# Last two expert batches: the order of shared products, router, first-layer products and gates

### What does this kernel compute?

```python
# after causal attention out projection, residual and layer norm: x is (4, 512, 128)
scores = sigmoid(x @ router_w.T) + router_bias      # 8 experts
top2   = two largest of scores, weights normalised   # "gates", 0 for the other six
shared = (silu(x @ sw1) * (x @ sw3)) @ sw2           # 256 wide
routed = sum over e of gate[e] * (gelu(x @ ew1[e]) @ ew2[e])   # 128 wide each
out    = x_residual + mod * (shared + routed)
```

### Which lines change?

Pieces of batch 2 and 3 are ordered anew. `AHEAD` puts 2A and 2B on TensorE in step 32, in front of the sums of the last group. The experts 0 to 3 of E become two pieces, E (0, 1) and G (2, 3). A new piece R does the last batch's router exponential on ScalarE (with two table loads) between the third batch's experts 3 and 4, and the first part of its router chain on VectorE; the other two parts come behind the products of experts 4 and 6. A new piece H does all eight hidden products and gelus of batch 3 before its shared products and gates, into a new tile `eall` of eight buffers; its gated products are written in place there. The drain ends with step 37 instead of 41.

```diff
@@ -2046,6 +2046,7 @@
         rm = sb("rm", [P, 12, NT])
         comb = sb("comb", [P, NT, P])
         combT = sb("combT", [P, L])
+        eall = sb("eall", [P, NE, L])
         shs = sb("shs", [P, 2, L])
         shg = sb("shg", [P, 2, L])
@@ -2093,18 +2094,28 @@
         WO, MEAN, VAR, REFINE, ROUTER, CHAIN = 9, 10, 11, 12, 13, 14
-        PIECES = {17: "0A 0C 0B 0D 0E 0F", 25: "1A 1C 1B 1D 1E 1F", 33: "2A 2C", 34: "2B 2D", 36: "2E",
-                  37: "2F 3A 3B", 41: "3C 3D 3E 3F"}
-        END = 42
+        PIECES = {17: "0A 0C 0B 0D 0E 0G 0F", 25: "1A 1C 1B 1D 1E 1G 1F", 33: "2A 2C", 34: "2D", 36: "2E",
+                  37: "2G 3R 2F 3H 3A 3C 3D 3E 3G 3F"}
+        AHEAD = {32: "2A 2B"}
+        EXPERTS = {"E": (0, 1), "G": (2, 3), "F": (4, 5, 6, 7), "H": ()}
+        END = 38
         def job(k, after):
             b = (k - after) // (2 * NT)
             return b if (k - after) % (2 * NT) == 0 and 0 <= b < B else None
-        def pieces(k):
-            return [(int(x[0]), x[1]) for x in PIECES.get(k, "").split()]
+        def pieces(k, table=PIECES):
+            return [(int(x[0]), x[1]) for x in table.get(k, "").split()]
+        def hidden_at(b, e):
+            return (4 + NE) * b + (4 if b + 1 < B else 0) + e + 1
+        def shared_at(b, n):
+            return (4 + NE) * b + (0 if b + 1 < B else NE) + n + 1
         def sums(k):
@@ -2258,7 +2269,7 @@
                     router(b)
             def hidden(b, e):
-                if e >= 2:
+                if e >= 2 or b + 1 == B:
                     pe.wait_ge(eh_ready, NE * b + e - 1)
                 pe.matmul(PS[:, 4 + e % 2, :], ew1[:, e, :], hT[:, b % 2, :], start=True, stop=True).then_inc(eh_mm, 1)
@@ -2272,7 +2283,7 @@
             def expert_out(b, e):
                 pe.wait_ge(eg_ready, NE * b + e + 1)
-                pe.matmul(PS[:, BSIDE, :], ew2[:, e, :], eg[:, e % 2, :], start=False,
+                pe.matmul(PS[:, BSIDE, :], ew2[:, e, :], eg[:, e % 2, :] if b + 1 < B else eall[:, e, :], start=False,
                           stop=(e == NE - 1)).then_inc(ey_mm, 1)
             def piece(k, b, x):
@@ -2306,13 +2317,15 @@
                         pe.wait_ge(res_ready, b)
                     for m in range(2):
                         pe.matmul(PS[:, BSIDE, :], sw2[:, m, :], shg[:, m, :], start=(m == 0), stop=False)
-                if x in "EF":
-                    for e in range(0 if x == "E" else 4, 4 if x == "E" else NE):
-                        if e + 2 < NE:
-                            hidden(b, e + 2)
-                        expert_out(b, e)
-                        if e in (1, 3):
-                            gates(b, e // 2 + 2)
+                if x == "H":
+                    for e in range(NE):
+                        hidden(b, e)
+                for e in EXPERTS.get(x, ()):
+                    if e + 2 < NE and b + 1 < B:
+                        hidden(b, e + 2)
+                    expert_out(b, e)
+                    if e in (1, 3):
+                        gates(b, e // 2 + 2)
             def step(k):
                 main, js = 0 <= k < STEPS, k + LEAD
@@ -2326,11 +2339,14 @@
                     times_v(k - 1)
                 if js < STEPS:
                     query_scores(js, 1)
+                for b, x in pieces(k, AHEAD):
+                    piece(k, b, x)
                 if k >= NT and k % NT == 0 and k // NT - 1 < GROUPS:
                     group_sums(k // NT - 1)
                 feed(k)
                 for b, x in pieces(k):
-                    piece(k, b, x)
+                    if (b, x) not in pieces(k - 1, AHEAD):
+                        piece(k, b, x)
             step(-5)
@@ -2376,11 +2392,18 @@
                     act.wait_ge(st_mm, NT * (n - 1))
                 act.activation(nmT[:, n % 2, :], PS[:, BSIDE, :], ACT.Copy).then_inc(nm_out, 1)
+            def router_exps(b):
+                act.wait_ge(rt_mm, b + 1)
+                if b:
+                    act.wait_ge(routed, ROUTER_OPS * b)
+                act.activation(rse[:].rearrange("p i e -> p (i e)"), PS[:, side(b), 0:NT * NE], ACT.Exp,
+                               scale=-1.0).then_inc(rt_out, 1)
             def piece(b, x):
                 if x == "A":
                     silu_table(nc)
                     for m in range(2):
-                        act.wait_ge(eh_mm, (4 + NE) * b + m + 1)
+                        act.wait_ge(eh_mm, shared_at(b, m))
                         if b:
                             act.wait_ge(sh_ready, 2 * b)
                         act.activation(shs[:, m, :], PS[:, m, :], ACT.Silu).then_inc(sh_silu, 1)
@@ -2389,11 +2412,19 @@
                     if b:
                         act.wait_ge(cb_mm, 4 * b)
                     act.activation(combT[:], PS[:, side(b), :], ACT.Copy).then_inc(ct_out, 1)
-                if x in "EF":
+                if x == "R":
+                    exp_ln_table(nc)
+                    router_exps(b)
+                    gelu_table(nc)
+                if x == "H":
+                    for e in range(NE):
+                        act.wait_ge(eh_mm, hidden_at(b, e))
+                        act.activation(eall[:, e, :], PS[:, 4 + e % 2, :], ACT.Gelu).then_inc(eh_ready, 1)
+                if x in EXPERTS and b + 1 < B:
                     if x == "E":
                         gelu_table(nc)
-                    for e in range(0 if x == "E" else 4, 4 if x == "E" else NE):
-                        act.wait_ge(eh_mm, (4 + NE) * b + 4 + e + 1)
+                    for e in EXPERTS[x]:
+                        act.wait_ge(eh_mm, hidden_at(b, e))
                         if NE * b + e >= 2:
                             act.wait_ge(eg_ready, NE * b + e - 1)
                         act.activation(eh[:, e % 2, :], PS[:, 4 + e % 2, :], ACT.Gelu).then_inc(eh_ready, 1)
@@ -2407,14 +2438,8 @@
                         exp_ln_table(nc)
                     inputs.rstd(act, B + b, side(b))
                 b = job(k, CHAIN)
-                if b is not None:
-                    if b == B - 1:
-                        exp_ln_table(nc)
-                    act.wait_ge(rt_mm, b + 1)
-                    if b:
-                        act.wait_ge(routed, ROUTER_OPS * b)
-                    act.activation(rse[:].rearrange("p i e -> p (i e)"), PS[:, side(b), 0:NT * NE], ACT.Exp,
-                                   scale=-1.0).then_inc(rt_out, 1)
+                if b is not None and b + 1 < B:
+                    router_exps(b)
                 if 0 <= k < STEPS:
                     weigh(k)
                 if k % NT == NT - 1 and 0 <= k + 1 < STEPS:
@@ -2563,18 +2588,26 @@
                 if x == "A":
                     for m in range(2):
                         v.wait_ge(sh_silu, 2 * b + m + 1)
-                        v.wait_ge(eh_mm, (4 + NE) * b + m + 3)
+                        v.wait_ge(eh_mm, shared_at(b, m + 2))
                         if b:
                             v.wait_ge(ey_mm, NE * b)
                         v.tensor_tensor(shg[:, m, :], shs[:, m, :], PS[:, 2 + m, :], ALU.mult).then_inc(sh_ready, 1)
-                if x in "EF":
-                    for e in range(0 if x == "E" else 4, 4 if x == "E" else NE):
-                        v.wait_ge(eh_ready, NE * b + e + 1)
-                        v.wait_ge(cb_mm, 4 * b + e // 2 + 1)
+                if x == "R":
+                    routes[b] = route(b)
+                    next(routes[b])
+                for e in EXPERTS.get(x, ()):
+                    v.wait_ge(eh_ready, NE * b + e + 1)
+                    v.wait_ge(cb_mm, 4 * b + e // 2 + 1)
+                    if b + 1 < B:
                         if NE * b + e >= 2:
                             v.wait_ge(ey_mm, NE * b + e - 1)
                         v.tensor_tensor(eg[:, e % 2, :], eh[:, e % 2, :], PS[:, e % HQ, :], ALU.mult).then_inc(eg_ready, 1)
+                    else:
+                        v.tensor_tensor(eall[:, e, :], eall[:, e, :], PS[:, e % HQ, :], ALU.mult).then_inc(eg_ready, 1)
+                    if b == B - 2 and e in (4, 6):
+                        next(routes[B - 1])
                 if x == "F":
                     v.wait_ge(ey_mm, NE * (b + 1))
                     if b:
```

### What did one profiled run look like?

How to read it: one execution, slowest core, us unless ns; L and a number is a source line. 1 busy time by engine, 2 the same in 40 slices (tenths; PEclk the granted TensorE clock), 3 DMA queues, 4 the chain that set the end, 5 groups by cost and what they waited for, 6 DMA issues and landing times. The chain is left out here.

```text
span 2508.2 us, 84934 instructions
## 1 busy us (share of the span) xinstructions
PE 2321.3 (93%) x33704; PEld 1328.3 (53%) x33704; DVE 1833.1 (73%) x4080; ACT 1575.6 (63%) x3933; POOL 1137.4 (45%) x1303
## 2 busy tenths in 40 slices
PE   6998599999999999999999999999999998799977
PEld 2333266666666666666666666666666663333323
DVE  4566587888877888878888787888877885465653
ACT  4765377667777767777677777667777764144433
POOL 1222365555555555555555555555555551031220
PEclk8999799999999999999999999999999999799988
DMA  2001122222222322223222232222222220000000
GB/s 67 1 5 34 37 57 53 54 70 65 57 54 47 83 58 56 53 57 75 55 58 54 62 75 48 58 54 66 70 50 53 56 47 11 28 1 5 1 5 9
DMA packets 200551, 115.89 MB, mean 46 GB/s; under 512 B 31841, under 2 KB 191457, under 8 KB 199905
## 3 DMA queue, kind: packets, MB, share of 16 engines
q1 hardware_dynamic: 200160, 110.45, 18.6%
HBM read 23.22 MB, written 1.05 MB: 10 GB/s over the span
## 5 line engine op out<-in xcount | busy, mean ns | idle before, releaser
L1819 POOL TENSOR_TENSOR slab<-slab 128x512 f32<-128x512 f32 x384 | 487.3, 1269 | 479.2 <-DVE slab L1876 478.1
L1826 POOL TENSOR_TENSOR slab<-slab,rnc 128x512 f32<-128x512 f32 x384 | 412.2, 1073 | 57.5 <-POOL rnc L1823 1.2
L1414 PE MATMUL PS<-bc,wmod 128*128 128x512 f32 x768 | 394.9, 596 | 6.9 <-PEq L82 5.1
L1692 ACT ACTIVATE oT<-PS 128x256 f32<-128x256 f32 x384 | 147.8, 385 | 364.1 <-PE PS L1509 364.1
L1869 DVE TENSOR_TENSOR slab<-PS,rc 128x512 f32<-128x512 f32 x384 | 263.2, 686 | 113.8 <-ACT qksq L1657 110.3
L1435 PEld LDWEIGHTS PS<-vv,i_h1T 64*32 64x32 f32 x9216 | 128.5, 106 | 306.1 <-issue 303.0
L1876 DVE TENSOR_TENSOR slab<-PS,rs 128x256 f32<-128x256 f32 x768 | 285.9, 414 | 0.0
L1882 DVE TENSOR_REDUCE ssr<-qksq 128x8 f32<-128x512 f32 x384 | 259.1, 675 | 0.0
L1448 PE MATMUL PS<-ident,slab 128*128 128x128 f32 x1536 | 251.9, 286 | 1.8 <-DVE slab L1876 1.8
L1663 ACT ACTIVATE qkT<-PS 128x512 f32<-128x512 f32 x384 | 228.0, 594 | 19.3 <-PE PS L1448 18.6
L1459 PE MATMUL PS<-bc,wmod 128*128 128x256 f32 x768 | 229.9, 381 | 0.0
(11 more groups left out here) (263 smaller groups left out, 4504.0 us busy)
## 6 DMA issues: line engine op xcount, KB each, us to landing
vv<-vrow SPq DMA_DIRECT2D x768, 65.0 KB, 2.1
vv<-vrow SPq DMA_DIRECT2D x576, 32.5 KB, 1.9
bc<-in_wqkv SPq DMA_DIRECT2D x24, 384.0 KB, 3.6
wmod<-X SPq DMA_DIRECT2D x192, 32.0 KB, 1.9
fx<-XA SPq DMA_DIRECT2D x48, 128.0 KB, 2.7
vv<-vrow SPq DMA_DIRECT2D x192, 16.2 KB, 1.8
wog<-in_wo SPq DMA_DIRECT2D x24, 128.0 KB, 2.3
w<-in_w SPq DMA_DIRECT2D x6, 341.0 KB, 3.1
```

Of the source, the lines that this page charges most:

```text
L1414: pe.matmul(PS[:, BQK[u % 2], :], xst[:, tile, :], wqkv[:, g, 0:2 * GW], start=True, stop=True).then_inc(qk_mm, 1)
L1819: pool.tensor_tensor(qka[:, slot], qkc[:, slot], qks[:, slot], ALU.add).then_inc(add_done, 1)
L1826: pool.tensor_tensor(qkr[:, slot].rearrange("p a h d -> p (a h) d"), qka[:, slot].rearrange("p a h d -> p (a h) d"), rnc[:, slot].unsqueez ...
```

### What were the times without the change?

| what | value |
|---|---|
| time, median of 3 runs | 2517.42 us (2512.87 to 2521.26) |
| profiled execution, its own time | 2509.98 us |
| its span | 2508.2 us |
| mean granted TensorE clock | 0.971 |
| TensorE matmul busy | 2321.3 us (93%) |
| VectorE busy | 1833.1 us (73%) |
| ScalarE busy | 1575.6 us (63%) |
| GpSimd busy | 1137.4 us (45%) |

### What was expected?

The order on TensorE was taken to set the end of the last 80 us. Terms -5.7 + 1.0 - 9.9 = -14.6 us, less 1.1 for waits not seen, gave 2503.9 us, range 2498.5 to 2510.

### Faster or slower?

About level: a run takes 0.34% less time than it did.

| what | before | after |
|---|---|---|
| time, median | 2517.12 us (9 runs, 2511.77 to 2521.28) | 2508.37 us (9 runs, 2501.22 to 2510.80) |
| ratio | | 0.9966, 95% interval 0.9952 to 0.9979 |
| profiled execution, its own time | 2509.98 us | 2510.80 us |
| its span | 2508.2 us | 2509.0 us |
| mean granted TensorE clock | 0.971 | 0.969 |

The change makes the kernel 8.75 us faster by the medians (0.34% by the ratio of all runs), with an interval of about 5 to 12 us. The two profiled executions do not show it in their spans: that of before was shorter than any of its nine timed runs, that of after was the longest of its nine. So the traces must be compared by stretches, from an instruction that both have. The start of the last probability-times-value product is such a mark: behind it lies all that the change reorders.

A forecast was written before the change was run, and what follows sets the result against it.

The forecast's parts named there:

- the front: Up to the third batch's variance product: moved products keep TensorE busy, projection takes 1.98 us, variance starts 5.7 us earlier.
- the middle: Third batch's experts: router chain and table loads are covered except half of the third part, plus 1.0 us.
- the end: From the last batch's first product to its last: 23.5 us instead of 33.4, 9.9 us less.
- waits not seen: Allowance of 1.1 us taken off the summed gain of 14.6 us.
- The failed step: At the last output projection: TensorE kept busy ahead of the sums gives full clock, sums 1.06 us, projection 1.98 us.
- For a slow clock: Alternative for the variance product's earlier start: 3.5 us instead of 5.7 if the clock is slow.
- The 1.4 us: Last group's sums: the pieces moved ahead end 1.4 us after the sums could start.
- the router's third part: Ahead of product 7 of the third batch: 1.9 us of chain, covered only in half, plus 1.0 us.
- The way to no change: Router parts (5.8 us) and loads (2.8) in series, sums 1.4 us late: 2517.5 us; within 0.3% had chance 0.14.

### Why was the prediction right, and which terms were off?

I predicted 2503.9 us (2498.5 to 2510) with 0.83 on faster by over 0.3%. Measured were 2508.37 us, ratio 0.9966 (0.9952 to 0.9979), and in a second comparison of the same two kernels 2503.95 us, ratio 0.9951 (0.9935 to 0.9968). Forecast were 13.5 us of gain; measured were 8.75 us, and 12.3 us by the ratio of the second comparison. The first of these lies only just beyond 0.3%, and its interval reaches down to 0.21%. From the last probability-times-value product to the end the trace is 12.65 us shorter (79.14 to 66.49). In three stretches this is 4.8 us less in the front (up to the last variance product), 1.4 us more in the middle (up to the last residual add of the third batch) and 9.3 us less in the end. The forecast had 5.7 less, 1.0 more and 9.9 less, 14.6 in all, and then took off 1.1 us for waits not seen. No row stood behind that 1.1; without it the sum lies 2 us above what the trace shows, so the closeness of 13.5 to 12.65 is in part luck.

**The main cause is the last router chain.** Before, TensorE stood 4.87 us waiting for the 26 small VectorE operations that make the last batch's gates, and the granted clock behind the wait was 0.50 for 8 us. The end fell from 34.2 to 24.9 us, with no product fewer. The prediction said 9.9 us less; it was 9.3. By the rows the last batch takes 33.6 us before (its first product starts at 2470.93, not at 2471.1 as the prediction read it) and 24.3 after, not 23.5: the eight early hidden products took 7.2 us, not 6.9, and the outputs with their gates 9.5, not 9.0. The prediction also said that some of the end's slow rows would run at full speed, and they did: the shared output took 1.98 us instead of 3.78.

How the 9.3 us divide is shown by a run of the old kernel with five filler products in the wait, repeats of a product whose result is written again anyway: in its one trace the end fell by 4.2 us to 30.0, all of it clock, as nothing was moved. The remaining 5.1 us are, but for 0.2, the wait itself. The time of that run (2514.40 us, ratio 0.9991, 0.9979 to 1.0003) agrees with that but does not prove it. The Trainium skill, "TensorE: Matmul & The Clock Gate", Part 1, says of the array that "the default state is throttled, and activity releases the throttle"; the filler run agrees, 1.00 behind a busy wait where it was 0.50 behind an idle one.

What the prediction did not see is that the change does this twice. With the last hidden products put back behind the gates, in two buffers, the end was 24.89 us (time 2507.48 us, ratio 0.9957); with the router put back behind the third batch, and the eight hidden products early, it was 24.89 us too (2503.92 us, ratio 0.9946). A chain of 5.8 us fits under 7.2 us of hidden products, and equally between the experts before. Either the eight buffers or the router's new place could be left out, and no loss was seen.

**The front was mis-sized.** The prediction took 5.7 us from moving the third batch's shared and first hidden products into TensorE's wait for the last sums, with the projection at its full speed of 1.98 us. The trace shows 4.8 us, and four more traces with this part 4.1 to 4.3 us, against the 22.3 us of before. With this part alone put into the old kernel, it took 2513.74 us against 2517.83, ratio 0.9984 (0.9971 to 0.9996), so the front's gain stands without the rest. The failed step is that busy TensorE ahead of the sums would keep the clock up through the projection: the sums did run in 1.07 us, but TensorE then waited 2.1 us for the scaled attention output, and the projection took 2.70 us (3.50 to 3.63 in the four others). The granted clock was 1.00 under the moved products and the sums and 0.76 in the 7 us around the projection. The projections of the three earlier batches took 1.98 us each in the trace of the kernel before. For a slow clock the prediction had 3.5 us, and the four other traces lie nearer to that than to 5.7. The 1.4 us by which the moved products were to delay the sums came as forecast (1.5 us by the rows).

**The middle was right in size for a wrong reason.** Predicted was 1.0 us for the router's third part ahead of expert 7; the trace shows 1.4 us. Only 0.3 of it is the router: expert 7 waits 0.70 us with the chain there, 0.39 with it moved away, and 0.37 in the kernel before, the last row below. The other 1.1 us are clock under the third batch's first experts. Before, the second and third expert products there ran at half and at full speed:

```profile
2454.83 1.92 PE L2275 MATMUL PS<-XA,ew 128*128 128x512 f32 x2
2456.58 1.02 PE L2263 MATMUL PS<-c_hT,ew 128*128 128x512 f32 x2
...
2469.97 1.13 PE L2275 MATMUL PS<-XA,ew 128*128 128x512 f32 x2 [0.37 <-DVE XA L2577]
```

After, both are slow; the first row is the hidden product ahead of them (timeline of the kernel after):

```profile
2461.53 2.08 PE L2274 MATMUL PS<-c_hT,ew 128*128 128x512 f32 x2 [3.35 <-ACT XA L2430]
2463.54 2.07 PE L2286 MATMUL PS<-XA,ew 128*128 128x512 f32 x2
2465.41 1.91 PE L2274 MATMUL PS<-c_hT,ew 128*128 128x512 f32 x2
```

These slow products come shortly behind a wait of 3.35 us for ScalarE's first gelu, which stands in all eight traces. The change does not touch it, and it and the 2.1 us before the projection are now the longest waits of TensorE in this stage. How many products are slow varies by itself: kernels without the early products had a middle of 22.7, 23.1 and 24.6 us (the first and the last of these with the same instructions there), those with them 24.1 to 25.1. Whether the early products make it worse on average, and so give back about a microsecond of the front, is left open by these few traces.

**The gap between 12.65 us and 8.75 us** is mostly the spread of executions. The local layers, far ahead of the first changed instruction, began their main product at 292.1 us in the trace of before and at 303.1 in that of after. The mean granted clock goes with this: over the first 300 us it was 0.89 in four of the eight traces, where that product began at 292.1 to 294.5 us, and 0.86 or 0.87 in the other four, where it began at 299.7 to 303.7. That the clock alone makes the 11 us is not shown. Both traces of the changed kernel began late, and both belong to executions among the longest of it (2510.80 and 2510.42 us). The fastest took 2501.22 us, 9.6 us less than the first of these. What lies behind the last probability-times-value product differed by only 1.5 us between the two traces (66.5 and 68.0 us), so the fastest execution must, by this estimate, have reached that product some 8 us earlier, and the late start is no fixed cost of the change. The repeated comparison gave 12.3 us (8 to 16), so there is no sign of a cost of 4 us elsewhere; a cost of 1 or 2 us these runs could not have seen. The Trainium skill, "TensorE: Matmul & The Clock Gate", Part 1, calls the number of slow matmuls at the start of a kernel "run-variable". These traces bear on it only indirectly, by the 0.86 to 0.89 of the first 300 us in kernels that are the same there; the two traces of the changed kernel both had 0.87.

**The way to no change did not come.** The prediction's case for no gain wanted the router's parts and table loads in series before the third batch's products, and the delay of the sums kept. The sums were delayed by 1.5 us, but the front was shorter all the same. The router's parts and loads lay under TensorE's work, with no wait for them but the 0.3 us. The loads themselves took 1.28 us each. The Trainium skill, "ScalarE: Activation LUTs", section "What ACT_TABLE_LOAD costs", puts 2.66 us on every switch, 1.28 of load and 1.38 of drain; here ScalarE went from the end of the exponential at 2470.56 to the gelu at 2471.86, so 1.30 us, and the measurement decides. At the page's 2.66 us each the two loads would by estimate have taken 5.3 us instead of 2.6.

### What carries over to other kernels?

When a short serial chain on one engine holds up the matmuls, put it under products that need nothing from it, and count one such cover only once: here the early router and the early hidden products each hid all of it, and together no more. Count the wait and the slow clock behind it as two terms, about 5 and 4.2 us here. Do not count on the full clock for a product that follows a wait of its own, even if TensorE was busy just ahead: the projection behind a wait of 2.1 us took 2.7 to 3.6 us, not 1.98.

### What did the runs show of the hardware that was not expected?

- Filler products into a bank that is written again anyway kept the clock at 1.00 (0.50 without them): with 4.45 us of them in a wait of 4.87 us the gates, shared output and first hidden product behind it took 1.14, 1.98 and 1.02 us instead of 2.09, 3.78 and 1.92.
- A busy TensorE just ahead of a short wait did not keep the clock: in five traces out of five the projection behind 7.4 busy us and a wait of 2.1 us took 2.70 to 3.63 us, against 1.98 for the three earlier batches in the trace of the kernel before.
- A gain of half a per cent can be read off one stretch of a trace and not off two whole executions: spans of the old and new kernel were 2508.2 and 2509.0 us, with 12.65 us of gain behind the start of the last probability-times-value product and 13.5 us of difference ahead of it. A stretch spreads too: the middle took 22.67 and 24.64 us in two traces with the same instructions there.
